# Bias and mask products of a four-layer graph network: fp32r parts on groups of partitions, and a new order of work

### What does this kernel compute?

```python
h = relu(layernorm(x))                       # x: 128 graphs x 128 nodes x 128 features
x = x + L0(h)                                # gated in, out and loop messages, with edge biases
h = relu(layernorm(x))
x = x + (diag(adj) @ h @ W[0] + triu(adj, 1) @ h @ W[1] + tril(adj, -1) @ h @ W[2] + bias)
h = relu(layernorm(x))
g = relu(adj @ (h @ Wg0 + bg0))              # = relu((adj @ h) @ Wg0 + rowsum(adj) * bg0)
g = relu(adj @ (g @ Wg1 + bg1))
for p in 1..4:                               # windows of p nodes through an LSTM of their own
    g[:, last node of each window] = lstm_last(Wih[p-1], Whh[p-1], bih[p-1] + bhh[p-1], windows(g, p))
x = x + g
h = relu(layernorm(x)) @ W                   # attention
e = leaky_relu(s1[:, :, None] + s2[:, None, :]);  e = where(adj == 0, -inf, e)
x = x + softmax(e) @ h
```

### What was edited?

The rows bg0 and bias come by one DMA that writes them to all 128 partitions (five rows in place of three). The column sums are made on all 128 partitions. VectorE makes the high part on all partitions and overwrites a group of partitions with the low part; constants of 1/64 and 1/32 in the other operand make up for the repeated partitions. The product is then one fp32r matmul over 128 (bias) or 96 (bg0) partitions. The mask is fp32r in place of bf16. The seven small DMAs, three ScalarE copies, two GpSimd subtractions and two constants go. All of `PLAN` is made anew; of it the const steps and some VectorE steps of the front are shown.

```diff
 STEPS["const"]
-        "act": ["t0", "semH", "t1", "Wg0H", "t2", "W1H", "W2H"],
+        "act": ["semH", "W1H", "Wg0H", "W2H"],
...
-        "pool": ["zero", "ones", "ident", "sem0", "sem1", "dg", "r0", "onesb", "semL", "r1", "Wg0L", "W4L", "W1L",
-                 "W3L", "W2L"],
+        "pool": ["ones", "zero", "ident", "dg", "sem0", "sem1", "semL", "Wg0L", "W4L", "W1L", "W2L", "W3L"],
...
 PLAN["dve"]["const"]
-            "identr": (1400,), "warm": (1536,), "half": (5729,), "in0": (6400,), "ebH": (6536,), "colsum": (6824,),
-            "in1": (7028,), "out0": (8389,), "a_in": (8526,), "out1": (8879,), "ebL": (9083,), "a_out": (13499,),
-            "W4H": (36929,), "gb": (42998,), "w2": (47228,), "gbO": (50871,), "W3H": (51189,), "gbIF": (53889,),
-            "w1": (57066,), "w2r": (68477,), "identb": (89784,), "w1r": (99668,), "maskb": (104604,),
-            "w2b": (106934,),
+            "identr": (1634,), "warm": (1770,), "half": (5994,), "ebH": (6400,), "out0": (7796,), "in0": (7987,),
+            "colsum": (8388,), "rsL": (8793,), "out1": (8997,), "ebL": (9201,), "in1": (9540,), "a_in": (9893,),
+            "a_out": (13375,), "W4H": (24032,), "biasH": (25935,), "gb": (28407,), "bgH": (29353,), "biasL": (30631,),
+            "bgL": (30835,), "gbO": (39309,), "W3H": (46155,), "gbIF": (48726,), "w2": (48992,), "w2r": (49815,),
+            "w2b": (72566,), "w1": (98651,), "w1r": (105148,), "maskr": (118200,),
 PLAN["dve"]["front"]
-            "ve1": (21946, 24093, 29040, 38539), "h1L": (26433, 29224, 33567, 44644),
+            "ve1": (23025, 24749, 29870, 39161), "h1L": (27192, 30023, 34408, 45547),
 PLAN["pool"]["const"]
-            "r0": (14939,), "onesb": (19219,), "semL": (19549,), "r1": (20738,), "Wg0L": (25681,), "W4L": (48668,),
-            "W1L": (49891,), "W3L": (58506,), "W2L": (59730,),
+            "semL": (20543,), "Wg0L": (40505,), "W4L": (50432,), "W1L": (51655,), "W2L": (52878,), "W3L": (54101,),
...
-            sp.dma_start(rest[0:1, 0:2, :], rows[:, 0:2, :]).then_inc(loaded["rows"], 16)
             load(1)
-            sp.dma_start(rows_bc[:, :, :], rows[:, 2:5, :].to_broadcast([P, 3, P])).then_inc(loaded["rows_bc"], 16)
+            sp.dma_start(rows_bc[:, :, :], rows[:, :, :].to_broadcast([P, 5, P])).then_inc(loaded["rows_bc"], 16)
...
-            sp.wait_ge(*after_const("act", "t2"))
-            sp.dma_start(bias_3[0:3, :], part[0:1, :, 1, :]).then_inc(bias_moved, 16)
-            for i in range(3):
-                sp.dma_start(bg0_9[3 * i:3 * i + 3, :], part[0:1, i:i + 1, 0, :].to_broadcast([1, 3, P])
-                             ).then_inc(pairs_moved, 16)
-                sp.dma_start(rs_9[3 * i:3 * i + 3, :], part[0:1, :, 2, :]).then_inc(pairs_moved, 16)
...
                 if step == "colsum":
                     dve.wait_ge(*after_const("pe", "colsum"))
-                    v.tensor_copy(rest[0:1, 2, :], bankA[-1][0:1, 0:P]).then_inc(done, 1)
+                    v.memset(share_r[:, :].bitcast(F32), 1.0 / 64)
+                    v.tensor_copy(rs_r[:, :], bankA[-1][:, 0:P]).then_inc(done, 1)
+                if step == "rsL":
+                    dve.wait_ge(*after_const("dve", "colsum"))
+                    v.tensor_tensor(rs_r[64:96, :], bankA[-1][64:96, 0:P], rs_r[64:96, :], ALU.subtract
+                                    ).then_inc(done, 1)
+                if step == "biasH":
+                    dve.wait_ge(loaded["rows_bc"], 16)
+                    v.tensor_copy(bias_r[:, :], rows_bc[:, 1, :]).then_inc(done, 1)
+                if step == "biasL":
+                    dve.wait_ge(*after_const("dve", "biasH"))
+                    v.tensor_tensor(bias_r[64:128, :], rows_bc[64:128, 1, :], bias_r[64:128, :], ALU.subtract
+                                    ).then_inc(done, 1)
+                if step == "bgH":
+                    dve.wait_ge(loaded["rows_bc"], 16)
+                    v.tensor_scalar(bg_r[:, :], rows_bc[:, 0, :], 1.0 / 32, None, ALU.mult).then_inc(done, 1)
+                if step == "bgL":
+                    dve.wait_ge(*after_const("dve", "bgH"))
+                    v.scalar_tensor_tensor(out=bg_r[32:64, :], in0=rows_bc[32:64, 0, :], scalar=1.0 / 32,
+                                           in1=bg_r[32:64, :], op0=ALU.mult, op1=ALU.subtract).then_inc(done, 1)
...
-                    mm_(bankA[-1][0:1, 0:P], ones[:, 0:1], adjT, start=True, stop=True).then_inc(done, 1)
+                    mm_(bankA[-1][:, 0:P], ones[:, :], adjT, start=True, stop=True).then_inc(done, 1)
...
                 if step == "hT":
-                    pe.wait_ge(*after_const("dve", "colsum"))
+                    pe.wait_ge(*after_const("dve", "rsL"))
...
                 if step == "sem":
-                    pe.wait_ge(bias_moved, 16)
-                    pe.wait_ge(*after_const("pool", "onesb"))
-                    mm_(as_b(bankA[c]), onesb[0:3, :], over_b(bias_3[0:3, :]), start=True, stop=False,
+                    pe.wait_ge(*after_const("dve", "biasL", "colsum"))
+                    mm_(as_b(bankA[c]), share_r[:, :], over_b(bias_r[:, :]), start=True, stop=False,
                         skip_group_check=True)
...
                 if step == "w0":
-                    pe.wait_ge(pairs_moved, 6 * 16)
-                    mm_(as_b(bankB[c]), bg0_9[0:9, :], over_b(rs_9[0:9, :]), start=True, stop=False)
+                    pe.wait_ge(*after_const("dve", "rsL", "bgL"))
+                    mm_(as_b(bankB[c]), bg_r[0:96, :], over_b(rs_r[0:96, :]), start=True, stop=False)
...
-                    mm_(as_b(bankA[c]), identb[:, :], over_b(maskb[:, :]), start=False, stop=True).then_inc(done, 1)
+                    mm_(as_b(bankA[c]), identr[:, :], over_b(maskr[:, :]), start=False, stop=True).then_inc(done, 1)
```

More of the change, by code:

```diff
@@ L73 @@
         "pe": ["warm0", "colsum", "warm1"],
-        "act": ["t0", "semH", "t1", "Wg0H", "t2", "W1H", "W2H"],
-        "dve": ["identr", "warm", "half", "in0", "ebH", "colsum", "in1", "out0", "a_in", "out1", "ebL", "a_out",
-                "W4H", "gb", "w2", "gbO", "W3H", "gbIF", "w1", "w2r", "identb", "w1r", "maskb", "w2b"],
-        "pool": ["zero", "ones", "ident", "sem0", "sem1", "dg", "r0", "onesb", "semL", "r1", "Wg0L", "W4L", "W1L",
-                 "W3L", "W2L"],
+        "act": ["semH", "W1H", "Wg0H", "W2H"],
+        "dve": ["identr", "warm", "half", "ebH", "out0", "in0", "colsum", "rsL", "out1", "ebL", "in1", "a_in",
+                "a_out", "W4H", "biasH", "gb", "bgH", "biasL", "bgL", "gbO", "W3H", "gbIF", "w2", "w2r", "w2b", "w1",
+                "w1r", "maskr"],
+        "pool": ["ones", "zero", "ident", "dg", "sem0", "sem1", "semL", "Wg0L", "W4L", "W1L", "W2L", "W3L"],
     },
@@ L106 @@
         "const": {
-            "warm0": (2156,), "colsum": (6400,), "warm1": (6622,),
+            "warm0": (2390,), "colsum": (6400,), "warm1": (6822,),
         },
         "front": {
[4 rows of a table removed]
-            "sem": (30753, 35745, 40570, 51837),
[4 rows of a table added]
+            "sem": (31553, 36563, 41405, 51838),
         },
         "gcn": {
-            "q": (39682, 44367, 50949, 61106), "w0": (43450, 46311, 54717, 63397), "w1": (47757, 49173, 57927, 65719),
-            "w2": (50061, 55635, 60218, 68016),
+            "q": (40517, 45238, 54736, 61142), "w0": (44303, 47182, 57213, 62918), "w1": (48118, 50950, 59552, 65328),
+            "w2": (50062, 56325, 62030, 67620),
         },
         "lstm": {
[5 rows of a table removed]
[5 rows of a table added]
         },
         "pair": {
[3 rows of a table removed]
[3 rows of a table added]
         },
         "last": {
[5 rows of a table removed]
[5 rows of a table added]
         },
         "att": {
[5 rows of a table removed]
[5 rows of a table added]
         },
@@ L148 @@
         "const": {
-            "t0": (12221,), "semH": (14708,), "t1": (19286,), "Wg0H": (21300,), "t2": (22567,), "W1H": (35282,),
-            "W2H": (50620,),
+            "semH": (19724,), "W1H": (22380,), "Wg0H": (35571,), "W2H": (48817,),
         },
         "front": {
[6 rows of a table removed]
[6 rows of a table added]
         },
         "gcn": {
-            "qH": (41757, 45457, 52040, 62394), "y0": (44569, 47431, 55837, 64607),
-            "hin": (51543, 56725, 61308, 69835),
+            "qH": (42719, 46328, 55826, 62232), "y0": (46826, 48320, 58351, 64127),
+            "hin": (51152, 57415, 63318, 68710),
         },
         "lstm": {
[7 rows of a table removed]
[7 rows of a table added]
         },
         "pair": {
[4 rows of a table removed]
[4 rows of a table added]
         },
         "last": {
[10 rows of a table removed]
[10 rows of a table added]
         },
         "att": {
[5 rows of a table removed]
[5 rows of a table added]
         },
@@ L200 @@
         "const": {
-            "identr": (1400,), "warm": (1536,), "half": (5729,), "in0": (6400,), "ebH": (6536,), "colsum": (6824,),
[4 rows of a table removed]
```

(72 more changed lines are left out.)

### What did one profiled run look like?

The page is one execution under the profiler, slowest core; times in us unless marked ns, Lnnn a source line. Parts: engine busy times, 40 slices in busy tenths (PEclk is TensorE's granted clock), DMA queues, the critical chain, the costliest instruction groups (busy, mean ns, idle before and its releaser), DMA issues.

```text
span 161.9 us, 2885 instructions; the slowest of 8 cores (161.0 to 161.9 us)
## 1 busy us (share of the span) xinstructions
PE 150.3 (93%) x929; PEld 122.0 (75%) x929; DVE 123.6 (76%) x424; ACT 120.8 (75%) x324; POOL 31.7 (20%) x55
## 2 busy tenths in 40 slices
PE   4889889899999999999999999999999999989992
PEld 1246655678988988889899987778889998655771
DVE  2646999969847456478859978588796898996994
ACT  3068678997796815989888677664868978999980
POOL 2443285231521705300000000000000021322000
PEclk9999999999999999999999999999999999999999
DMA  3698700000000000000000000000000000000035
GB/s 86 144 205 210 261 24 3 1 4 0 0 6 0 0 4 2 0 0 0 0 0 4 0 2 0 4 0 0 2 0 4 0 0 0 0 4 2 0 98 164
DMA packets 7227, 4.99 MB, mean 31 GB/s; under 512 B 811, under 2 KB 6316, under 8 KB 7212
## 3 DMA queue, kind: packets, MB, share of 16 engines
q1 hardware_dynamic: 7212, 4.81, 11.6%
HBM read 3.76 MB, written 1.05 MB: 30 GB/s over the span
## 4 chain that ended last, share of the span: by engine, by line
PE 57%; DVE 26%; ACT 10%; DMA 3%; issue 2%; SPq 1%; DVEq 0%
PE bank L1046 9%; PE bank L999 7%; PE bank L1040 6%; PE bank L1032 6%; PE bank L1034 6%; PE bank L987 4%; DVE u L660 3%; ACT h L821 3%; DMA graph_t<-in_graph 3%; DVE st L625 3%; ACT z L861 2%; DVE xin L785 2%; PE bank L1007 2%; PE bank L1026 2%; PE bank L1021 2%; PE bank L945 2%
## 5 line engine op out<-in xcount | busy, mean ns | idle before, releaser
L861 ACT ACTIVATE z<-bank,gb 128x128 f32<-128x128 f32 (+3 forms) x102 | 42.6, 460 | 8.8 <-PE bank L1046 4.7
L1046 PE MATMUL bank<-e,WhhT 128*128 128x128 f32 (+2 forms) x160 | 30.0, 332 | 0.4 <-DVE e L726 0.2
L532 POOL TENSOR_TENSOR rs<-ve,half 128x4 f32<-128x4 f32 x16 | 17.8, 1114 | 51.5 <-DVE ve L635 51.5
L1046 PEld LDWEIGHTS bank<-e,WhhT 128*128 128x128 f32 x160 | 23.2, 191 | 4.1 <-DVE e L726 1.3
L821 ACT ACTIVATE h<-x,nb,rs 128x128 f32<-128x128 f32 x48 | 19.9, 491 | 3.1 <-POOL nb L535 3.1
L1032 PE MATMUL bank<-hH,WihH 128*128 128x256 f32 (+2 forms) x72 | 22.1, 325 | 0.0
L1034 PE MATMUL bank<-hH,WihL 128*128 128x256 f32 (+2 forms) x72 | 20.6, 300 | 0.0
L1040 PE MATMUL bank<-hL,WihH 128*128 128x256 f32 (+2 forms) x72 | 17.4, 304 | 0.6 <-DVE hL L743 0.6
L1032 PEld LDWEIGHTS bank<-hH,WihH 128*128 128x128 f32 x72 | 13.6, 189 | 0.7 <-DVE hH L740 0.3
L1034 PEld LDWEIGHTS bank<-hH,WihL 128*128 128x128 f32 x72 | 13.7, 190 | 0.4
L1040 PEld LDWEIGHTS bank<-hL,WihH 128*128 128x128 f32 x72 | 11.6, 189 | 1.8 <-DVE hL L743 1.2
(11 more groups left out here) (141 smaller groups left out, 338.9 us busy)
## 6 DMA issues: line engine op xcount, KB each, us to landing
xin<-in_x SPq DMA_DIRECT2D x8, 128.0 KB, 5.0
WihT<-in_wih_t SPq DMA_DIRECT2D x1, 1024.0 KB, 11.4
out<-xin SPq DMA_DIRECT2D x8, 128.0 KB, 1.9
WhhT<-in_whh_t SPq DMA_DIRECT2D x1, 768.0 KB, 8.8
mats<-in_sem_gcn_w SPq DMA_DIRECT2D x1, 320.0 KB, 9.9
graph_t<-in_graph SPq DMA_DIRECT2D x1, 256.0 KB, 4.6
rows_bc<-in_rows SPq DMA_DIRECT2D x1, 192.0 KB, 6.0
attW<-in_att_w SPq DMA_DIRECT2D x1, 64.0 KB, 8.0
```

Source lines behind the costliest of these rows:

```text
L532: g.tensor_tensor(rs[c][:, :], ve[c][:, 0, :], half[:, :], ALU.pow).then_inc(done, 1)
L861: return a(dst, src, ACT.Tanh, bias=gb[:, p - 1, which:which + 1], scale=(1.0 if which == G else 0.5) * (1.0 if p == 1 else 0.5))
L1046: ins = mm_(dst, weights[:, which * P:(which + 1) * P], x_, start=False, stop=True, skip_group_check=True)
```

### How long did it take before?

| what | value |
|---|---|
| time, median of 3 runs | 165.21 us (164.54 to 165.22) |
| profiled execution: its own time, its span | 164.81 us, 161.9 us |
| span of the 8 cores | 161.0 to 161.9 us |
| busy, share of the span | PE 93%, VectorE 76%, ScalarE 75%, GpSimd 20% |
| chain of waits, by engine | PE 57%, VectorE 26%, ScalarE 10%, DMA 3% |
| the two GpSimd subtractions of the bf16 split (line 508) | start at 15.8 and 22.7 us, 1.02 and 0.95 us |
| the three ScalarE copies of the split (line 807) | 13.0 to 25.0 us, 0.51 us each |
| VectorE, mask as bf16, 128x128 (line 592) | 0.22 us |
| VectorE, copy of 128x256 to fp32r (line 577) | 0.29 us |
| TensorE weight load of the mask product, bf16 | 98 ns |

### Faster or slower?

The kernel now needs 2.9% less time.

The kernel after takes 160.59 us, median of 4 runs (159.5 to 160.74), against 165.22 us; the ratio is 0.971 with a 95% interval of 0.967 to 0.976. The forecast was 165.4 us, no change that matters. It was wrong.

What follows compares the result with a forecast made beforehand. The prediction took VectorE as the limit in the first 35 us, where the change acts, and TensorE as always busy from 40 us; 165.2 + 1.2 - 1.2 + 0.2 = 165.4 us, range 163.6 to 167.3 us.

Steps and rivals of the forecast that it cites:

- TensorE's products change little: Twelve changed TensorE products: 393 ns for fp32r against 384 for bf16; with a slower weight load, 0.2 us added.
- The new order moves the end by some tenths, I take none of it: Order of work, end of the kernel: may shift it some tenths of a us either way; counted as nothing.
- VectorE gets six steps, 1.2 us: VectorE, ahead of the third chain's h1L: six const steps, W4H 0.42 us and five others 0.8, add about 1.2 us.
- VectorE is spared 1.2 of the 2.0 us that its gate products lose beside GpSimd: Line 660 gate products, first 35 us: slowed 2.0 us beside GpSimd's subtractions; 0.6 us of each stretch, 1.2 us, won.
- The DMAs that go were not waited for: First 35 us: the removed DMAs were not waited for, so nothing is won there directly.
- The rival: Slow gate products come from GpSimd work that stays; added VectorE steps and weight loads count: about 167.0 us; chance of slower 0.35.

### Why was the prediction wrong?

The main cause of the outcome, 160.59 us against 165.22: the largest part of the gain, about 2 of the 4.6 us by which TensorE came earlier, comes from the eight small bias products, because they now run over 128 or 96 partitions and not over 3 or 9. A product over 3 or 9 partitions held TensorE for 0.32 us and cost its successor 0.20 us more, as the successor's weights began to load 0.32 us after its own and not 0.12; over 128 or 96 partitions the pair takes 0.46 us instead of 0.75. Eight times 0.29 is 2.3 us, and TensorE gained about 2.1 us in the stretch that holds them. The kernel before with nothing changed but these products filled with zeros up to 128 partitions, and three memsets for it, took 162.05 us (ratio 0.983, 0.977 to 0.989). TensorE's lead grew by 0.28 to 0.30 us at each of the eight there, 1.8 us net; another 0.7 us came from the memsets, which moved a GpSimd step off VectorE's gate products. The rest of the gain is about 1.4 us ahead of the bias products, where VectorE's gate products are no longer held up by GpSimd, and 1.1 to 1.4 us from the new order in the late stages.

Point by point:

- "TensorE's products change little": **this is the step that failed.** It compared the mean busy times, 393 ns for an fp32r product and 384 for a bf16 one, and saw the type as the only difference. It also put the whole change into the first 35 us, where VectorE is the limit, while the eight products stand from 33.8 to 68.5 us (core 1), all of them where TensorE is busy without a gap. Busy times of pipelined products overlap and say nothing of what one adds. The chain of waits of the kernel before had the price: 0.32 us for the product and 0.43 for the one behind it, where others of 512 columns took 0.23. And the type was not the reason: fp32r over the old 3 and 9 partitions made the kernel slower, 1.008 (1.004 to 1.012), while the new products made bf16 again cost 0.22 us. The term stood at +0.2 us and should have been about -2 (eight times 0.29 us is 2.3, of which 1.8 to 2.1 show).
- "The new order moves the end by some tenths, I take none of it": the second step that failed. With the late stages back in their old order the kernel after took 162.1 us, ratio 0.984 instead of 0.971. TensorE gained 1.1 us between its 440th and its 920th product over the kernel before, and 1.4 over the kernel with the late stages put back; 0.7 of it lies between the 600th and the 680th, where the low product parts of the last LSTM are made. The chain of waits of the kernel before had VectorE in it there (on core 1 most of 106 to 120 us; the last H and L parts 1.08 and 1.10 us), so there was something for an order to win. It isn't won on VectorE alone: with the new late order on VectorE only, the undisturbed cores won 0.5 us up to the 660th product and lost it and more behind, 76.7 us for those 480 products against 76.2 with the old order everywhere and 74.8 with the new one.
- "VectorE gets six steps, 1.2 us": too much. The weight copy and three bias steps take 0.7 us in sequence where VectorE is full (0.33, 0.13, 0.09 and 0.13 us to the start of the next on core 1); the two low parts, 0.6 us, came just before a wait for ScalarE of 0.72 us.
- "VectorE is spared 1.2 of the 2.0 us that its gate products lose beside GpSimd": the mechanism was right and the size too small. The four gate products of the first chain went from 1.57 to 1.80 us to 1.14, those of the second from 2.53 to 1.12; in the old order, where GpSimd's step semL still ran beside the second four, they kept 1.89. With the two terms mended, the front should gain 1.3 us (2.0 - 0.7), and the 107th product came 1.4 us earlier. In the forecast they cancelled. The agreement is a sum from the rows of one core: no run took this part alone, and in the zero-filled kernel 1.4 us less of gate products brought TensorE only 0.7 us, with a new wait of 0.38 us for ScalarE behind it.
- "The DMAs that go were not waited for": held; on the slowest core of either trace the one DMA for which TensorE waits is that of graph (0.5 and 0.6 us), which stays.
- The rival put the time at 167.0 us, on the guess that GpSimd's disturbance would stay. It went: 1.14 and 1.12 us for four gate products.

The Trainium skill, "TensorE: Matmul & The Clock Gate", section "LDWEIGHTS (loading the stationary operand)", says that a weight load takes the time of its columns, not of its rows. The loads bear that out roughly: 90 ns for 3 or 9 rows and 95 to 100 for 128, all bf16. The cost was not in the load of the small product but in when the next one could begin. The same page, in the table of "Why this matters for your kernels", has a single product over 32 partitions take as long as one over 128. The duration of the single product agrees: 0.38 us for the bf16 one over 9 partitions and over 128 alike. Its price between other products does not follow from that: 0.52 us with the successor's delay over 3 or 9 partitions, 0.22 or 0.23 over 128.

The Trainium skill, "SBUF — State Buffer", section "SBUF: two separate sides", says that a VectorE instruction with two SBUF inputs and a GpSimd instruction that reads SBUF exclude each other for their whole length, whichever starts first. The gate products have two such inputs, and one by one their durations agree. Undisturbed they last 0.34 us and start 0.27 us apart; one that starts just after a GpSimd subtraction lasts until about its end (core 1, before):

```profile
22.34 0.95 POOL L508 TENSOR_TENSOR rest<-rest,part 1x384 f32<-1x384 f32 x1
22.45 0.99 DVE L660 SCALAR_TENSOR_TENSOR u<-h,gg,u 128x128 f32<-128x128 f32 x1
```

So of the four gate products of this second chain, 2.53 us together, two are undisturbed and two last about 1 us. They agree in the exception too: beside four GpSimd memsets of 0.20 us, which read nothing, four gate products took 1.12 us. They do not agree for GpSimd's power step on 128x4 elements, which reads SBUF as well: in the kernel after it ran from 25.66 us for 1.21 us on core 1 while four gate products took the undisturbed 1.14 us from 25.55, and there the measurement decides.

### What carries over to other kernels?

In a full TensorE stretch read a product's price from the chain of waits, together with that of its successor, and not from its mean busy time; a bias or correction product over a few partitions between full ones is worth padding or spreading over all of them. Put GpSimd's wide subtractions where VectorE has no instruction with two SBUF inputs, or take them away: each held one gate product for about 1 us. An order of work is one thing over all engines: with a better order on one engine only, 0.5 us were won and more than that given back. In the better order here each L part stands right behind its H part where a product waits for it. And a term that "changes little" is worth a look at where its instructions stand: these eight stood where TensorE was the limit.

### What did the runs show of the hardware that was not expected?

- A product over 3 or 9 partitions holds back the weight load of the next product over 128: behind 9 partitions it began 0.32 us after the product's own load, behind 128 0.12. With fp32r and few partitions the product itself cost 0.42 us, with bf16 0.32, and over 96 or 128 partitions either type 0.22 to 0.23.
- Some cores run their warm-up products slower than others, and are late to the end. In the profiled run of the bf16 kernel in the new order, core 1 and core 2, in that sequence:

```profile
6.69 2.97 PE L934 MATMUL bank<-warm 128*128 128x512 bf16 x13
```

```profile
7.48 4.87 PE L934 MATMUL bank<-warm 128*128 128x512 bf16 x13
```

  Core 1 ended at 156.9 us and core 2 at 159.0. The granted clock of both reads 1.00 from 6 to 13 us, so the records do not name the cause. On the slow core TensorE waited 0.8 us for the second input (graph), on the other 0.6. In the profiled run of the kernel before the eight cores took 2.98 to 3.69 us for these thirteen products; in the kernels with the wider column sum 2.97 to 5.24. The time is that of the slowest core, so this hides up to 2 us of what a typical core gains: in the old order with the new products a typical core gained 1.75 us and the measured time 0.6% only. The wider column-sum product ahead of them is not needed for it: the kernel before with only the types changed, whose column sum is the narrow one, had a core that took 4.37 us and ended at 164.1 us, the others at 162.0 to 163.5. Whether it makes such cores more frequent was not tried.
